# Three output tiles of the last chunk summed inside its slots, and the remaining tail tiles spread over five banks

### Which function is being tuned?

```python
xn = layernorm(x)
proj = xn @ W_in.T;  u, gate = split(proj)            # 2048 channels each
u = silu(causal_conv4(u));  ts, B, C = rms(split(u @ W_x.T))
dt = softplus(ts @ W_dt.T + b_dt);  A = -exp(A_log)
state = state * exp(dt * A) + (dt * u) * B            # over 1024 tokens, 16 states a channel
y = sum_n(state * C) + u * D
y = y * silu(gate)
s = y @ W_out.T                                       # 2048 -> 1024: the output tiles
out = x + s * silu(ffn(xn))                           # ffn: W, b, rank-32 mixture
```

### What was edited?

The first three output tiles of the last chunk (24 to 26) are no longer made from `yb` after the slots. From tick 66 on, TensorE adds in each slot the 128-channel slice that the slot before has finished (`accumulate`: three matmuls, straight from `sgi`, into three banks that are free by then), with the weight slices loaded into the `wg` buffers. The last slice follows in the tail. From tick 66 on `rest` of a tile runs at step 6 of the slot that finishes it, where before it ran at step 1 of the next one. The other five tiles (27 to 31) take five banks of their own; the first quarter of tile 27 stands in the last slot, ahead of its last two `sums`. The last channel slice of those five is read from `sgi`, so the second half of `yb` is read without it, one tick earlier.

```diff
+ACC = 3
+LAST = OT * (NC - 1)
+TICKS = OLAG + 2 * (NC * OT - ACC)
...
+def tail_out(t):
+    k = t - TAIL
+    return LAST + min(k, max(ACC + 1, ACC + k // 2))
...
+        acc_banks = (ps[0], p_s1, p_ss)
+        tail_banks = (p_z, p_s0, ps[5], ps[6], p_y, p_z)
+        def p_o(no):
+            if LAST <= no < LAST + ACC:
+                return acc_banks[no - LAST]
+            return tail_banks[no - LAST - ACC] if no >= LAST else p_s0
...
+            def load_wa(m):
+                sp.dma_start(wg[:, m % 2, 0:ACC * P].rearrange("p (o c) -> p o c", o=ACC),
+                             w_o[0:ACC, :, m * P:(m + 1) * P].rearrange("o p c -> p o c")).then_inc(ld_g[m % 2], 16)
...
             def load_y(co, h):
+                a, b = MT // 2 * h, MT // 2 * (h + 1)
+                if (co, h) == (NC - 1, 1):
+                    b -= 1
+                sp.wait_ge(st_y, 16 * (MT * co + b))
...
+                    if gs - 2 >= XT - MT:
+                        sp.wait_ge(pe_ac, gs - 1 - XT + MT)
                     load_gate(gs)
...
+                if t == XT:
+                    sp.wait_ge(pe_g, XT - MT)
+                    load_wa(0)
+                    load_wa(1)
+                if XT + 1 < t < TAIL and t - XT < MT:
+                    sp.wait_ge(pe_ac, t - XT - 1)
+                    load_wa(t - XT)
...
+                if t == TAIL - 1:
+                    load_y(NC - 1, 1)
+                if t >= TAIL:
+                    if t == TAIL:
+                        load_rest(LAST)
+                    sp.wait_ge(pe_o, 2 * no + 1 + j)
+                    if no + 1 < NC * OT - ACC:
+                        load_o(no + 1, j)
+                    for o in range(tail_out(t), tail_out(t + 1)):
+                        store_out(o)
+                        if o + 1 < NC * OT:
+                            load_rest(o + 1)
...
+            def accumulate(m):
+                pe.wait_ge(ld_g[m % 2], 16 * (XT - MT + m + 2 - m % 2) // 2)
+                pe.wait_ge(dve_y, XT - MT + m + 1)
...
+                for o in range(ACC):
+                    ins = mm(acc_banks[o], wg[:, m % 2, o * P:(o + 1) * P], sgi[:, m % 2, :], start=(m == 0), stop=(m == MT - 1))
+                ins.then_inc(pe_ac, 1)
...
+                    y = sgi[:, k % 2, :] if i >= LAST and k == MT - 1 else yb[:, k, :]
+                    ins = mm(bank, wo[:, k * P:(k + 1) * P], y, start=(k == 0), stop=(k == MT - 1))
...
                     sums(gs, 0)
+                    if t > XT + 1:
+                        accumulate(t - XT - 2)
                     sums(gs, 1)
                     quarter(no, 2 * j + 1)
                     for q in range(2, NU):
+                        if t == TAIL - 1 and q == NU - 2:
+                            quarter(LAST, 0)
                         sums(gs, q)
                 else:
-                    quarter(no, 2 * j)
+                    if t > TAIL:
+                        quarter(no, 2 * j)
+                    if t == TAIL + 1:
+                        accumulate(MT - 1)
                     quarter(no, 2 * j + 1)
...
-                    if q == 1 and t > OLAG and j == 0:
+                    if q == 1 and OLAG < t <= XT + 1 and j == 0:
                         rest(no - 1)
+                    if q == 6 and t > XT and j == 1:
+                        rest(no)
```

More of the change, by code:

```diff
@@ L43 @@
 OLAG = LAG + MT
-TICKS = OLAG + 2 * NC * OT
+ACC = 3
+LAST = OT * (NC - 1)
+TICKS = OLAG + 2 * (NC * OT - ACC)
 TAIL = LAG + XT
@@ L256, in build @@
         pe_y, dve_a, dve_ud, dve_y = sem("pe_y"), sem("dve_a"), sem("dve_ud"), sem("dve_y")
-        pe_o, dve_po, dve_o = sem("pe_o"), sem("dve_po"), sem("dve_o")
+        pe_o, pe_ac, dve_po, dve_o = sem("pe_o"), sem("pe_ac"), sem("dve_po"), sem("dve_o")
         block = ctx.enter_context(nc.Block())
@@ L297, in load_o @@
                 w = MT * P // 2
-                sp.dma_start(wo[:, h * w:(h + 1) * w], w_o[o % OT, :, h * w:(h + 1) * w]).then_inc(ld_o[h], 16)
+                i = o % OT if o < LAST else o % OT + ACC
+                sp.dma_start(wo[:, h * w:(h + 1) * w], w_o[i, :, h * w:(h + 1) * w]).then_inc(ld_o[h], 16)
             def load_xn(c):
@@ L305, in load_y @@
             def load_y(co, h):
-                m = MT // 2 * h
-                sp.wait_ge(st_y, 16 * (MT * co + MT // 2 * (h + 1)))
-                sp.dma_start(yb[:, m:m + MT // 2, :], y_d[co, m:m + MT // 2].rearrange("m p t -> p m t")).then_inc(ld_y[h], 16)
+                a, b = MT // 2 * h, MT // 2 * (h + 1)
+                if (co, h) == (NC - 1, 1):
+                    b -= 1
+                sp.wait_ge(st_y, 16 * (MT * co + b))
+                sp.dma_start(yb[:, a:b, :], y_d[co, a:b].rearrange("m p t -> p m t")).then_inc(ld_y[h], 16)
             def load_b(c, n):
@@ L367, in _ @@
                     sp.wait_ge(dve_y, gs)
+                if 1 <= gs < XT:
                     sp.dma_start(y_d[(gs - 1) // MT, (gs - 1) % MT], sgi[:, (gs - 1) % 2, :]).then_inc(st_y, 16)
@@ L459, in _ @@
                     load_y(0, 1)
-                if t >= OLAG:
-                    if j == (1 if t < TAIL else 0):
+                if OLAG <= t < TAIL:
+                    if j == 1:
                         load_rest(no)
[L463 to L470, removed]
+                    sp.wait_ge(pe_o, 2 * no + 1 + j)
+                    load_o(no + 1, j)
+                    if j == 0 and no % OT == OT - 1:
+                        load_y(no // OT + 1, 0)
                     if j == 0 and no % OT == 0 and no > 0:
                         load_y(no // OT, 1)
-                    if t >= TAIL and j == 1:
-                        store_out(no)
+                if t == TAIL - 1:
[3 more added lines that the diff above has]
+                        load_rest(LAST)
+                    sp.wait_ge(pe_o, 2 * no + 1 + j)
+                    if no + 1 < NC * OT - ACC:
+                        load_o(no + 1, j)
+                    for o in range(tail_out(t), tail_out(t + 1)):
+                        store_out(o)
+                        if o + 1 < NC * OT:
+                            load_rest(o + 1)
             sp.wait_ge(st_o, 16 * OT * NC)
@@ L623, in sums, with quarter @@
                 ins.then_inc(pe_y, 1)
-            def quarter(no, r):
-                bank = p_s1 if no >= OT * (NC - 1) and no % 2 else p_s0
+            def accumulate(m):
+                pe.wait_ge(ld_g[m % 2], 16 * (XT - MT + m + 2 - m % 2) // 2)
+                pe.wait_ge(dve_y, XT - MT + m + 1)
+                if m == 0:
+                    pe.wait_ge(dve_ssn, NC)
+                    pe.wait_ge(dve_conv, (K_CONV - 1) * XT)
+                    pe.wait_ge(act_sg, XT - MT)
+                for o in range(ACC):
+                    ins = mm(acc_banks[o], wg[:, m % 2, o * P:(o + 1) * P], sgi[:, m % 2, :], start=(m == 0), stop=(m == MT - 1))
+                ins.then_inc(pe_ac, 1)
+            def quarter(i, r):
+                no = i if i < LAST else i + ACC
+                bank = p_o(no)
                 if r % 2 == 0:
-                    pe.wait_ge(ld_o[r // 2], 16 * (no + 1))
-                    if no % OT == 0:
-                        pe.wait_ge(ld_y[r // 2], 16 * (no // OT + 1))
+                    pe.wait_ge(ld_o[r // 2], 16 * (i + 1))
+                    if i % OT == 0:
+                        pe.wait_ge(ld_y[r // 2], 16 * (i // OT + 1))
                 if r == 0:
@@ L633, in quarter @@
                         pe.wait_ge(act_sg0, MT)
-                    elif no <= OT * (NC - 1):
+                    elif no < LAST:
                         pe.wait_ge(dve_o, no)
-                    else:
-                        pe.wait_ge(act_sg, XT - MT)
-                        pe.wait_ge(dve_o, no - 1)
+                    elif i == LAST:
+                        pe.wait_ge(dve_dt, XT)
+                        pe.wait_ge(act_nd, XT)
+                    elif i == LAST + 1:
+                        pe.wait_ge(dve_o, LAST)
+                    elif i < LAST + 4:
+                        pe.wait_ge(dve_m, n_mult(XT - 1, NU - 1, U - 1))
+                    elif i == LAST + 4:
+                        pe.wait_ge(dve_y, XT)
+                    else:
+                        pe.wait_ge(dve_o, LAST + ACC + 1)
                 for k in range(MT // 4 * r, MT // 4 * (r + 1)):
-                    ins = mm(bank, wo[:, k * P:(k + 1) * P], yb[:, k, :], start=(k == 0), stop=(k == MT - 1))
+                    y = sgi[:, k % 2, :] if i >= LAST and k == MT - 1 else yb[:, k, :]
+                    ins = mm(bank, wo[:, k * P:(k + 1) * P], y, start=(k == 0), stop=(k == MT - 1))
                 if r % 2 == 1:
@@ L1164, in rest @@
             def rest(no):
-                bank = p_s1 if no >= OT * (NC - 1) and no % 2 else p_s0
-                dve.wait_ge(pe_o, 2 * no + 2)
+                bank = p_o(no)
+                if LAST <= no < LAST + ACC:
+                    dve.wait_ge(pe_ac, MT)
+                else:
```

(4 more changed lines are left out.)

### Where does the old version spend its time?

One profiled execution on the slowest core, in us unless ns is written; L12 is line 12 of the kernel. 1 busy time (PEld: TensorE's weight loads), 2 busy tenths in 40 slices (PEclk: granted clock), 3 DMA queues, 4 the chain that ended last, 5 costly groups with the idle time before them and its releaser, 6 DMA issues.

```text
span 2463.6 us, 19720 instructions
## 1 busy us (share of the span) xinstructions
PE 2272.9 (92%) x5404; PEld 970.6 (39%) x5404; DVE 2097.6 (85%) x2547; ACT 1297.3 (53%) x2306; POOL 2003.3 (81%) x869
## 2 busy tenths in 40 slices
PE   7999999999998999999999999999985888888889
PEld 4553344444443343334433343334432333333334
DVE  4424899999997999999999999999999999999801
ACT  4655466655664566555566555665555454444300
POOL 0004889999997999999999999999999999999700
PEclk9999999999999999999999999999997999999999
DMA  4436233332326533333347433233335221211333
GB/s 157 153 119 237 71 105 104 106 99 76 105 95 243 207 108 115 125 103 114 125 152 293 137 109 117 99 118 122 104 104 220 76 78 61 67 58 58 103 132 115
DMA packets 137581, 301.32 MB, mean 122 GB/s; under 512 B 22208, under 2 KB 38848, under 8 KB 133376
## 3 DMA queue, kind: packets, MB, share of 16 engines
q1 hardware_dynamic: 137472, 300.07, 35.8%
HBM read 228.18 MB, written 71.70 MB: 122 GB/s over the span
## 4 chain that ended last, share of the span: by engine, by line
PE 42%; DVE 30%; issue 10%; POOL 9%; ACT 7%; DMA 1%; SPq 0%; DVEq 0%; ACTq 0%; POOLq 0%
PE ps L530 17%; DVE hb L1119 10%; DVE da L1119 9%; PE ps L640 6%; PE ps L622 6%; POOL hb L1260 6%; PE ps L605 6%; DVE ps L1148 4%; ACT da L878 4%; POOL hb L1272 3%; DVE hb L1136 3%; PE da L530 2%; PE ps L557 1%; PE ps L495 1%; DVE xc L1088 1%
## 5 line engine op out<-in xcount | busy, mean ns | idle before, releaser
L1260 POOL TENSOR_TENSOR hb<-dtu,bb 128x1024 f32<-128x1024 f32 x512 | 1194.2, 2360 | 38.5 <-DVE dtu L1104 38.2
L878 ACT ACTIVATE da<-ndt,aex 128x512 f32<-128x512 f32 x1024 | 682.6, 686 | 859.8 <-DVE hb L1136 596.3
L1272 POOL TENSOR_TENSOR hb<-hb,cb 128x1024 f32<-128x1024 f32 x352 | 829.3, 2359 | 105.9 <-ACT states L885 83.4
L622 PE MATMUL ps<-hb,idt 128*128 128x512 f32 x1024 | 478.2, 605 | 55.3 <-DVE hb L1136 27.8
L640 PE MATMUL ps<-yb,wo 128*128 128x512 f32 x1024 | 473.5, 617 | 59.9 <-DVE xo L1170 49.6
L1119 DVE TENSOR_TENSOR_SCAN hb<-da,hb 128x512 f32<-128x512 f32 x384 | 454.5, 1210 | 39.5 <-ACT da L878 35.9
L1119 DVE TENSOR_TENSOR_SCAN hb<-da,states,hb 128x512 f32<-128x512 f32 x320 | 392.0, 1267 | 13.5 <-ACT da L878 12.7
L1148 DVE TENSOR_TENSOR ps<-ps,hb 128x512 f32<-128x512 f32 x512 | 347.8, 679 | 40.4 <-PE ps L622 31.6
L530 PE MATMUL ps<-xn,wx 128*128 128x512 f32 x768 | 346.7, 605 | 4.3 <-issue 4.3
L530 PE MATMUL ps<-xn,wg 128*128 128x512 f32 x768 | 340.8, 593 | 4.4 <-ACT fo L813 4.4
L640 PEld LDWEIGHTS ps<-yb,wo 128*128 128x128 f32 x1024 | 201.6, 199 | 324.4 <-issue 324.4
(11 more groups left out here) (127 smaller groups left out, 1683.7 us busy)
## 6 DMA issues: line engine op xcount, KB each, us to landing
wx<-w_in SPq DMA_DIRECT2D x64, 512.0 KB, 3.7
wo<-w_o SPq DMA_DIRECT2D x64, 512.0 KB, 3.5
wg<-w_g SPq DMA_DIRECT2D x48, 512.0 KB, 3.5
u_d<-uo SPq DMA_DIRECT2D x64, 256.0 KB, 2.0
ui<-u_d SPq DMA_DIRECT2D x64, 256.0 KB, 3.2
bb<-bc_d SPq DMA_DIRECT2D x16, 1024.0 KB, 8.2
cb<-bc_d SPq DMA_DIRECT2D x16, 1024.0 KB, 6.4
sgi<-sg_d SPq DMA_DIRECT2D x64, 256.0 KB, 3.6
```

Source lines behind the costliest of these rows:

```text
L622: ins = mm(p_y, idt[:], hb[:, q, n, :], start=(q == 0 and n == 0), stop=(q == PE_U[c] - 1 and n == U - 1))
L878: f(da[:, n, :], ndt[:, gs % 2, :], ACT.Exp, scale=aex[:, gs % 2, k:k + 1]).then_inc(act_da, 1)
L1260: nc.gpsimd.tensor_tensor(hb[:, q], w, bb[:, q * U:(q + 1) * U, :], ALU.mult).then_inc(pool_b, 1)
L1272: nc.gpsimd.tensor_tensor(hb[:, q], hb[:, q], cb[:, q * U:(q + 1) * U, :], ALU.mult).then_inc(pool_c, 1)
```

### How fast was the old version?

| what | value |
|---|---|
| median of 3 runs | 2464.77 us |
| the profiled execution's own time | 2465.85 us |
| its span | 2463.6 us |
| busy: TensorE / VectorE / GpSimd / ScalarE | 2272.9 / 2097.6 / 2003.3 / 1297.3 us |
| granted TensorE clock, mean | 0.974 |
| matmuls of the output tiles (L640) | 473.5 us, 1024 records |
| TensorE waiting at L640 for `xo` of L1170, 1870 to 2330 us | 46.6 us in 8 waits, longest 12.8 |
| VectorE's last gated product, end of the slots | 2333.16 to 2333.85 us |
| the last store of an output tile issued | 2461.19 us |

### Did it help?

Run time went down by 2.2%.

The changed kernel takes 2410.93 us, the median of 4 runs (2408.41 to 2416.36), against 2464.93 us for the kernel before (4 runs): 54.0 us less, a ratio of 0.9784 with a 95% interval of 0.9772 to 0.9795. The profiled execution took 2416.36 us and is the longest of the four, so spans read from its trace lie some 5 us above the median's.

What follows compares the result with a forecast made beforehand. GpSimd and VectorE were taken to bound the last chunk's slots, TensorE alone the tail behind them. 2464.8 - 58.8 (tail) + 2.6 (last slice) + 5 (output-round waits) = 2413.6; predicted 2413 us, between 2404 and 2425.

Steps and rivals of the forecast that it cites:

- The tail loses 58.8 us: Tail: three tiles less are 41.2 us, waits of 10.35 and 3.00 us go, slow matmuls around them about 4.3 us.
- 2.6 us come back for the last slice: Tail: the last slice of the three tiles, six records, adds 2.6 us.
- an early quarter saves 3.4 us: Last slot: the early quarter's eight records run there, and the quarter saves its 3.4 us later.
- The late y read costs its wait and a stretch of slow matmuls behind it: Tail: the 10.35 us wait for yb's second half goes; matmuls around both gaps ran about 4.3 us slow.
- The output rounds are so tight that TensorE waits 5 us for wo in the tail: Tail: rounds of about 8 us with wo loads queued behind; TensorE waits 1 to 2 us at some halves, 5 in all.
- The new matmuls fit in TensorE's free time: Last chunk's slots: 2.6 us of new matmuls a slot should fit in TensorE's free time.
- It fits above all because the waits for rest end: Slots: TensorE's waits for rest end when rest moves into the tile's own slot, making the new matmuls fit.
- The last slot comes out about even: Last slot: 6.0 us of new records meet about 3 us of idle time; the early quarter saves 3.4 us later.
- The forecast's way to slower: Slots: accumulation ahead of sums that free hb and p_y; 4 us in each of 15 gives about 2473 us; slower 0.02.

### Why the prediction came out near, and which of its steps failed

The main cause of the measured gain is that three output tiles left the tail and were summed, 128 channels at a time, on TensorE time that stood idle in the slots. With the accumulation alone taken out of the changed kernel, it took 2448.14 us against 2410.93 us: 37.2 of the 54.0 us. The second part is the read of y that no longer waits for the last slot's store: with that read alone put back the kernel took 2423.30 us, 12.4 us more, 11.2 of them in the tail.

The forecast was 2413 us and the measured time 2410.93. Step by step:

- **The tail loses 58.8 us (41.2 for three tiles, 13.35 for two gaps, 4.3 for matmuls that ran slow around them), 2.6 us come back for the last slice, and an early quarter saves 3.4 us.** Right: that is 59.6 us less, and the time behind VectorE's last gated product, which ends the slots, fell from 129.75 to 70.2 us, 59.5 us less. One term is a little high: 256 records of 0.43 us are 110.1 us, and the slow stretches took 113.96 us, so the slow matmuls cost 3.9 us and not 4.3. The 41.2 us for the tiles, less the last slice's 2.6 us, is 38.6 us; with the accumulation alone taken out the tail was 38.7 us longer.
- **The late y read costs its wait and a stretch of slow matmuls behind it.** Right. With the read put back TensorE waited 9.13 us, and eight records then took 5.39 us against 3.60 us ahead of the gap. In that trace the granted clock was 0.50 from 2350 to 2352 us, just as the wait ended, 0.82 from 2352 to 2358 us, and 1.00 from 2356 to 2362 us. The Trainium skill's page "TensorE: Matmul & The Clock Gate", section "What's actually happening", says that an idle array goes from 2.4 to 1.2 GHz and comes back when it is busy; that trace agrees, by these three figures. That the read can start earlier at all rests on its sources: it must not touch the tile that the last slot still has to store. In the kernel with the late read, the read was issued at 2341.74 us, 2.04 us after the store of 2339.70. The Trainium skill's page "DMA: Bandwidth & Descriptors", section "Two DMAs through the same engine are not ordered", says that the completion semaphore is what orders a read behind a store.
- **The output rounds are so tight that TensorE waits 5 us for wo in the tail.** Wrong: it waited 0 us. This is the term that was mis-sized. A round (the store of a tile, the loads of `xo` and `go` for the next one, VectorE's two steps) was forecast at about 8 us, and while TensorE did not hold it up it took 6.8 to 7.0 us, about as long as half a tile on TensorE, 6.87 us. Two rounds, as SyncE issued them after the change:

```profile
2353.31 0.34 SPq L369 DMA_DIRECT2D out<-xo  x1
2355.33 0.33 SPq L348 DMA_DIRECT2D xo<-xt  x1
2355.71 0.43 SPq L349 DMA_DIRECT2D go<-g_d  x1
2356.18 0.43 SPq L323 DMA_DIRECT2D wo<-w_o  x1
2360.21 0.34 SPq L369 DMA_DIRECT2D out<-xo  x1
...
2363.08 0.43 SPq L323 DMA_DIRECT2D wo<-w_o  x1
2367.03 0.34 SPq L369 DMA_DIRECT2D out<-xo  x1
```

  From store to store it is 6.90 and 6.82 us, and each round sends one half of wo. The first of them is 2.02 us for the store, 3.43 us for the two loads together, which were issued 0.38 us apart, and 1.45 us for VectorE. The durations that the forecast went by add up to 9.3 us if the two loads run one behind the other and to about 7 us if they run side by side, as they did. The store landed in 2.0 us, where the tail before had a median of 2.4, and wo took 4.7 us where it had 3.3:

```profile
wo<-w_o SPq DMA_DIRECT2D x8, 512.0 KB, 4.7
out<-xo SPq DMA_DIRECT2D x9, 256.0 KB, 2.0
xo<-xt SPq DMA_DIRECT2D x8, 256.0 KB, 2.6
go<-g_d SPq DMA_DIRECT2D x8, 256.0 KB, 2.9
```

  The margin was small. The half of wo issued at 2363.08 us landed 4.8 us later, at about 2367.9, and TensorE began the tile that needs it at 2368.82.

- **The new matmuls fit in TensorE's free time, so the slots stay as they are.** Too favourable: the slots ended 10.0 us later in the profiled execution, by estimate about 5.5 us in a median run. About 9.0 of the 10.0 us have a row. 1.4 us is the rest of the 24th tile, which now stands ahead of the last slot's end and not behind it. 1.78 us is a single wait for go at the start of the chunk: two slices of weights were issued right ahead of it, at 1881.0 us, and go at 1882.54. All three kernels that load such slices have this wait (1.78, 1.37 and 1.58 us); the kernel before and the one without accumulation do not. The others are VectorE's waits for the last sums of a slot: 1.15 us more in the last slot (3.23 against 2.08 us), and 6.3 us in 8 waits against 1.6 us in 3 between 1890 and 2300 us, 4.7 us more. The longest of these, 1.0 to 1.2 us each, are in slots in which TensorE's clock fell (last section). The forecast's way to slower, 4 us in each of 15 slots, stayed far off. VectorE's waits after the change, then that wait for go:

```profile
DVE ps L1231 <- PE ps L666: 6.3, 8, 1.2
```

```profile
1891.18 0.70 DVE L1245 TENSOR_TENSOR ps<-ps,go 128x512 f32<-128x512 f32 x1 [1.78 <-DMA go<-g_d]
```

- **It fits above all because the waits for rest end.** Right, and stronger than told. With rest put back alone into the next slot the kernel took 2421.31 us, 10.4 us more; TensorE's wait of 4.82 us was back, and a pair of slots took 58.0 us in place of 56.9. In the kernel before, where TensorE had room, the same wait cost nothing that shows: with rest moved and no accumulation added, a pair took 56.3 us against 56.1.
- **The last slot comes out about even.** Nearly: the early quarter, 3.4 us, went out of the tail, and the last sums came 1.15 us later to VectorE.

That the total came so close is luck in part, because two errors offset each other: about 5 us of waits that did not come, and about 5.5 us of slot growth that did. Of the gain, 37.2 and 12.4 us are shown by a run each. The 4.4 us that are left of 54.0 are a balance: of the 59.5 us by which the tail became shorter, 59.5 - 38.7 - 11.2 = 9.6 us belong to neither run (among them the early quarter of 3.4 us and the first gap of 3.0 us with its slow matmuls), and about 5 us of growth in the slots go against them. These parts were not tried one by one. That the wait for go comes with the accumulation is shown; that it is the weight slices ahead of it in the queue is read from the order of the issues and was not tried by itself.

### What carries over to other kernels?

A tail that one engine fills alone is shortened by moving its matmuls into an earlier stage where that engine has idle time and whose products are complete piece by piece, as here 128 channels a slot. Before doing so, find what that engine waits for in the earlier stage: a wait that costs nothing while there is room starts to cost as soon as the room is used, so the wait has to go with the same change. And in a tail that reads back what the last step stored, take the last piece from the buffer that still holds it, so that the read does not wait for the store.

### What was not expected of the hardware?

A wait of 2.90 us was enough for TensorE's clock to fall, though not every time. In the changed kernel rest stands ahead of the last scans of its slot, so the last sums come later, and TensorE waits 2.90 us where it waited 1.82 before:

```profile
2214.32 9.03 PE L666 MATMUL ps<-hb,idt 128*128 128x512 f32 x20
2226.24 3.78 PE L666 MATMUL ps<-hb,idt 128*128 128x512 f32 x4 [2.90 <-DVE hb L1210]
2229.95 2.07 PE L615 MATMUL ps<-ssn_zp,ws 64*128 64x512 f32 x2
2231.95 5.53 PE L707 MATMUL ps<-yb,wo 128*128 128x512 f32 x8
```

The granted clock was 1.00 from 2214 to 2223 us, while TensorE worked, and 0.50, the lower of its two levels (1.2 GHz), from 2226 to 2232 us, behind the wait. Four records that took 1.98 us elsewhere took 3.78 us, and the quarter behind them 5.53 us in place of 3.60; VectorE then waited 1.17 us for those sums.

In the changed kernel all seven waits of 2.90 us in the last chunk were followed by slow records, four in 2.89 to 3.78 us. In the kernel without accumulation, which has the same seven waits, four were (3.22 to 3.37 us), and three were followed by four records in 1.98 us, as at 2163 us. The slots follow this: with rest in its own slot and no accumulation, a slot with rest took 28.5 us where the clock held and 29.2 to 29.4 us where it fell; in the changed kernel such slots took 28.9 to 29.8 us. What decides whether the clock falls in such a wait, no run here shows.

It also makes the kernel less even. The four runs of the change had mean clocks of 0.974, 0.977, 0.978 and 0.983 and took 2416.36, 2410.78, 2411.08 and 2408.41 us, and their spread of 8.0 us is twice that of the kernel before (3.9 us). The other two kernels with rest in its own slot spread over 6.2 and 7.4 us, and the one with rest back in the next slot over 3.0 us.
